# Chunks of the second image written in place by ACT and GpSimd, a new bank order, and the first load from two queues

**Profiler page.** The page is one execution under the profiler, slowest core; times in us unless marked ns, Lnnn a source line. Parts: engine busy times, 40 slices in busy tenths (PEclk is TensorE's granted clock), DMA queues, the critical chain, the costliest instruction groups (busy, mean ns, idle before and its releaser), DMA issues.

```text
span 474.7 us, 18162 instructions; the slowest of 8 cores (471.1 to 474.7 us)
## 1 busy us (share of the span) xinstructions
PE 418.8 (88%) x8136; PEld 374.7 (79%) x8136; DVE 325.2 (68%) x499; ACT 271.4 (57%) x426; POOL 181.3 (38%) x173
## 2 busy tenths in 40 slices
PE   0189999799989898999997899989989999999996
PEld 0088898667779896777997799867769997777896
DVE  3588977878877766786764444677886766777443
ACT  1096544578866567885421233567885555888221
POOL 1017898735533335442220454314551112454000
PEclk9999999989999999999999999999999999999999
DMA  7958983010000777001976400000000212000022
GB/s 186 297 117 172 198 177 112 1 21 3 5 3 23 159 160 182 16 3 35 244 183 153 104 3 1 2 1 3 4 3 3 53 37 54 3 3 4 18 54 69
DMA packets 42237, 34.03 MB, mean 72 GB/s; under 512 B 33952, under 2 KB 37808, under 8 KB 42160
## 3 DMA queue, kind: packets, MB, share of 16 engines
q1 hardware_dynamic: 42160, 32.88, 30.3%
HBM read 13.01 MB, written 6.42 MB: 41 GB/s over the span
## 4 chain that ended last, share of the span: by engine, by line
PE 53%; DVE 13%; ACT 11%; POOL 6%; DMA 4%; issue 4%; SPq 4%; DVEq 0%; ACTq 0%; POOLq 0%
PE PS L546 8%; PE PS L606 7%; PE PS L674 6%; POOL R L1486 6%; ACT zr L951 5%; PE PS L697 5%; PE PS L659 3%; PE PS L553 3%; DMA out<-O 3%; PE PS L631 3%; PE PS L590 2%; DVE R L1262 2%; PE PS L571 2%; PE PS L668 2%; PE PS L587 2%
## 5 line engine op out<-in xcount | busy, mean ns | idle before, releaser
L1486 POOL TENSOR_TENSOR R<-zr,R 128x672 f16<-128x672 f32 x52 | 76.0, 1462 | 87.7 <-DVE R L1262 87.7
L1084 DVE TENSOR_TENSOR Y<-PS,Y 128x768 f16<-128x768 f32 x56 | 53.6, 958 | 21.0 <-ACT Y L959 21.0
L546 PE MATMUL PS<-w,xs 128*128 128x192 f16 (+2 forms) x840 | 60.5, 230 | 6.6 <-DVE O L1290 1.8
L546 PEld LDWEIGHTS PS<-w,xs 128*128 128x128 f16 x840 | 58.2, 98 | 8.2 <-issue 5.7
L951 ACT ACTIVATE zr<-PS,b1s 128x448 f32<-128x448 f32 x112 | 54.4, 537 | 12.1 <-PE PS L606 5.2
L606 PE MATMUL PS<-zr,m1w 64*128 64x336 f16 x672 | 58.6, 307 | 2.3 <-ACT zr L951 1.9
L1084 DVE TENSOR_TENSOR I<-PS,I 112x896 f16<-112x896 f32 x32 | 34.9, 1090 | 35.3 <-ACT I L972 35.2
L972 ACT CAST I<-PS 112x896 f16<-112x896 f32 x32 | 29.0, 905 | 51.9 <-PE PS L674 51.9
L1254 DVE SCALAR_TENSOR_TENSOR zr<-PS,scol,zr 128x672 f16<-128x672 f32 x56 | 51.2, 916 | 7.2 <-ACT zr L942 6.8
L942 ACT ACTIVATE zr<-PS,scol 128x672 f16<-128x672 f32 x56 | 45.8, 820 | 14.0 <-PE PS L590 11.5
L959 ACT CAST Y<-PS 128x768 f16<-128x768 f32 x56 | 44.7, 798 | 13.2 <-PE PS L631 11.9
(11 more groups left out here) (137 smaller groups left out, 947.1 us busy)
## 6 DMA issues: line engine op xcount, KB each, us to landing
xc<-in_x SPq DMA_DIRECT2D x28, 224.0 KB, 4.6
out<-O SPq DMA_DIRECT2D x32, 196.0 KB, 2.5
xs<-xring SPq DMA_DIRECT2D x28, 114.0 KB, 3.9
Y<-in_x SPq DMA_DIRECT2D x14, 224.0 KB, 6.6
T<-xs SPq DMA_DIRECT2D x10, 228.0 KB, 4.2
zr<-in_cw SPq DMA_DIRECT2D x2, 864.0 KB, 8.2
xp<-xring SPq DMA_DIRECT2D x28, 57.0 KB, 2.7
T<-xring SPq DMA_DIRECT2D x12, 114.0 KB, 2.4
```

The lines of the kernel that those rows point to most:

```text
L546: mm(o[:, lo * C:(hi + 1) * C], xsw[:, bass.ds((kk * ROWS + row) * WP + dx, LW)], w16[:, w0:w0 + (hi - lo + 1) * C], start=(row == 0 and d ...
L1084: return v.tensor_tensor(o, a, b_, op)
L1486: v.tensor_tensor(bands(slot, 1), rt[:, slot, :, :, :], bands(slot, 0), ALU.subtract).then_inc(S["r_lo"], 1)
```

**Timings so far.**

- time, median of 3: 476.42 us
- the profiled execution: 476.57 us, span of its slowest core 474.7 us
- PE (matmul) busy: 418.8 us (88%)
- DVE busy: 325.2 us (68%)
- ACT busy: 271.4 us (57%)
- GpSimd (POOL) busy: 181.3 us (38%)
- chain that ended last: PE 53%, DVE 13%, ACT 11%, POOL 6%, DMA 4%, SPq 4%
- PE busy in 20 to 25 us / before 20 us: 2.43 us / none
- PE busy in 250 to 260, 260 to 270, 270 to 280 us: 7.59, 8.03, 10.00 us
- transfers xs<-xring: x28, 114.0 KB each

**Computes.**

```python
def reference(x, conv_w, att_w1, att_w2, w1, w2, b1, b2):   # x: (16, 64, 112, 112) f32
    # layer 0: group norm (32 groups), then a 3x3 conv whose weights are mixed per image
    g = _gn(x)
    aw = softmax(relu(mean(g, (2, 3)) @ att_w1.T) @ att_w2.T)          # 4 experts
    x = x + einsum("bkohw,bk->bohw", conv3x3(g, conv_w), aw)
    # layer 1: group norm, one level of a dual-tree wavelet transform, two complex
    # block-diagonal products on the bands, and the inverse transform
    yl, yh = _dtcwt_fwd(_gn(x))       # filters of 13 and 19 taps along W, then along H
    r1, i1 = relu(complex_mult(yh, w1) + b1)
    yh2 = complex_mult((r1, i1), w2) + b2
    return x + _dtcwt_inv(yl, yh2)
```

**Change tried.** ACT and GpSimd write the parts of a chunk directly into xs, in two instructions of 64 partitions each instead of one of 128 (the lower half of the picture has its parts in swapped partitions, as the first image's has). The ring and its row copies go; xp and xq are copied from xs. The pair copies of a chunk are issued right behind its shifts, and the load of a later chunk behind them. GpSimd waits for each of its own low parts. In the second image the conv takes banks of both halves of the picture in turn. The column steps that PE runs ahead of the sums become 7, from 5, and DVE's chain moves with them. The first image is loaded with five transfers from the sync queue and five from ACT's queue.

```diff
+X0_LOADS = [(0, 1), (1, 3), (3, 5), (5, 6), (6, 7)]
+BANK_ORDER = [0, 1, 8, 2, 9, 3, 10, 4, 11, 5, 12, 6, 7, 13]
...
-        xring = sb("xring", [128, 2, 2, CH, WP], fp16)
...
+        def bank_rows(b, kk):
+            return bass.ds((BANK_ORDER[kk] if b else kk) * ROWS, ROWS)
+
+
+        def last_chunk(bank):
+            return NCH - 1 if bank in (NCH - 1, NCH) else min(bank % NCH + 1, NCH - 1)
...
-            def stack_rows(q):
-                for part in range(2):
-                    for f in range(2):
-                        r0 = 1 + f * HALF + q * CH
-                        sp.dma_start(xs[64 * part:64 * part + 64, r0:r0 + CH, :],
-                                     xring[64 * f:64 * f + 64, q % 2, part, :, :]).then_inc(xs_in[q % 2], 16)
-
-
             def stack_pairs(q):
                 for odd in range(2):
                     for f in range(2):
-                        m0 = (f * HALF + q * CH) // 2 + 1 - odd
+                        m0, r0 = (f * HALF + q * CH) // 2 + 1 - odd, 1 + f * HALF + q * CH + 1 - odd
                         sp.dma_start(xp[64 * odd:64 * odd + 64, m0:m0 + CH // 2, :],
-                                     xring[64 * f:64 * f + 64, q % 2, 0, 1 - odd:CH:2, :]).then_inc(xs_in[q % 2], 16)
+                                     xs[block_parts(f * NCH)[0], r0:r0 + CH - 1:2, :]).then_inc(xs_in[q % 2], 16)
 
 
             def shift_chunk(q):
@@ -404,8 +405,7 @@
                     a = (1 + f * HALF + q * CH) * WP
                     for shift in range(2):
                         sp.dma_start(xq[64 * shift:64 * shift + 64, a - shift:a - shift + CH * WP],
-                                     xring[64 * f:64 * f + 64, q % 2, 0, :, :].rearrange("p r w -> p (r w)"))\
-                          .then_inc(xq_late[q - SPLIT], 16)
+                                     xsw[block_parts(f * NCH)[0], a:a + CH * WP]).then_inc(xq_late[q - SPLIT], 16)
...
-                    for slot in range(2):
-
-                        sp.wait_ge(xs_in[slot], 128 * ((nn - 1) * XS_CHUNKS[slot] + SPLIT // 2))
+                    sp.wait_ge(S["chunk_hi"], 2 * ((nn - 1) * NCH + SPLIT))
                     for f in range(2):
                         r0 = 1 + f * HALF
-                        shifted(r0 - 1 if f == 0 else r0, r0 + SPLIT * CH, xq_in)
...
                     if e % 2:
-                        sp.wait_ge(S["chunk_lo"], (nn - 1) * NCH + q + 1)
-                        if q + 2 < NCH:
-                            load_chunk(nn, NCH + q + 2)
-                        stack_rows(q)
+                        sp.wait_ge(S["chunk_hi"], 2 * ((nn - 1) * NCH + q + 1))
                         if p == 1:
                             shift_chunk(q)
-                    if e % 2 == 0 or e == NE - 1:
                         stack_pairs(q)
+                        if q + 2 < NCH:
+                            sp.wait_ge(S["chunk_lo"], 2 * ((nn - 1) * NCH + q + 1))
+                            load_chunk(nn, NCH + q + 2)
...
+            for j, (q0, q1) in enumerate(X0_LOADS):
+                sp.dma_start(x0[0:64, q0 * CK:q1 * CK], xin[0, 0, :, q0 * CK:q1 * CK]).then_inc(x0_in[j], 16)
             sp.dma_start(k["stat"][:], A["stat"]).then_inc(S["stats_in"], 16)
-            for q in range(NCH):
-                for f in range(2):
-                    sp.dma_start(x0[64 * f:64 * f + 64, q * CK:(q + 1) * CK], xin[0, f, :, q * CK:(q + 1) * CK])\
-                      .then_inc(x0_in[q], 16)
...
+                pe.wait_ge(S["chunk_lo"], 2 * ((n - 1) * NCH + q + 1))
+                pe.wait_ge(xs_in[q % 2], (n - 1) * (64 * XS_CHUNKS[q % 2]) + 64 * (q // 2 + 1))
...
-                        if kk + 1 < NCH:
-                            chunk_in(b, kk + 1)
-                        if SPLIT <= kk + 1 < NCH:
-                            pe.wait_ge(xq_late[kk + 1 - SPLIT], 64 * b)
-                        if kk == 4:
-                            chunk_in(b, NCH - 2)
-                            chunk_in(b, NCH - 1)
+                        q = last_chunk(BANK_ORDER[kk])
+                        if q > last_chunk(BANK_ORDER[kk - 1]):
+                            chunk_in(b, q)
+                            if q >= SPLIT:
+                                pe.wait_ge(xq_late[q - SPLIT], 64 * b)
                         pe.wait_ge(S["x1_sum"], b * NCONV + kk - 1)
-                        conv_bank(kk, kk % 2)
+                        conv_bank(BANK_ORDER[kk], kk % 2)
...
-                column_step(u0, 0, 4, S1_BANKS[0], 4)
+                for s in range(4, 7):
+                    column_step(u0, 0, s, S1_BANKS[s % 4], 4)
...
-                for s in range(5, 8):
+                for s in range(7, 10):
...
-            def ring_hi(nn, q, slot, source, stacked):
+            def chunk_hi(nn, q, source):
                 act.wait_ge(S["chunk_norm"], (nn - 1) * NCH + q + 1)
-                if stacked is not None:
-
-                    act.wait_ge(xs_in[slot], ((nn - 1) * XS_CHUNKS[slot] + stacked) * 128)
-                    if q - 2 >= SPLIT:
-                        act.wait_ge(xq_late[q - 2 - SPLIT], 64 * nn)
-                copy(xring[:, slot, 0, :, 1:1 + W], source.rearrange("p (r w) -> p r w", r=CH))\
-                    .then_inc(S["chunk_hi"], 1)
+                for f in range(2):
+                    hi, r0 = block_parts(f * NCH)[0], 1 + f * HALF + q * CH
+                    copy(xs[hi, r0:r0 + CH, 1:1 + W], source[hi].rearrange("p (r w) -> p r w", r=CH)).then_inc(S["chunk_hi"], 1)
...
+            for j, (q0, q1) in enumerate(X0_LOADS):
+                act.dma_start(x0[64:128, q0 * CK:q1 * CK], xin[0, 1, :, q0 * CK:q1 * CK]).then_inc(x0_in[j], 16)
...
-                for _ in range(5):
+                for _ in range(7):
...
-            def ring_lo(nn, q, slot, source):
-                pool.wait_ge(S["chunk_hi"], (nn - 1) * NCH + q + 1)
-                v.tensor_tensor(xring[:, slot, 1, :, 1:1 + W], source.rearrange("p (r w) -> p r w", r=CH),
-                                xring[:, slot, 0, :, 1:1 + W], ALU.subtract).then_inc(S["chunk_lo"], 1)
+            def chunk_lo(nn, q, source):
+                for f in range(2):
+                    n, r0 = 2 * ((nn - 1) * NCH + q) + f + 1, 1 + f * HALF + q * CH
+                    rows, (hi, lo) = slice(r0, r0 + CH), block_parts(f * NCH)
+                    pool.wait_ge(S["chunk_hi"], n)
+                    v.tensor_tensor(xs[lo, rows, 1:1 + W], source[hi].rearrange("p (r w) -> p r w", r=CH),
+                                    xs[hi, rows, 1:1 + W], ALU.subtract).then_inc(S["chunk_lo"], 1)
+                    pool.wait_ge(S["chunk_lo"], n)
...
+                        pool.wait_ge(S["rp_lo"], (u + later) * NR + r + 1)
...
```

More of the change, by code:

```diff
@@ L276, in dynconv_dtcwt_kernel @@
         xq_late = [ctx.enter_context(nc.semaphore(f"xq_late{q}")) for q in range(SPLIT, NCH)]
-        x0_in = [ctx.enter_context(nc.semaphore(f"x0_in{q}")) for q in range(NCH)]
+        x0_in = [ctx.enter_context(nc.semaphore(f"x0_in{j}")) for j in range(len(X0_LOADS))]
         o_out = [ctx.enter_context(nc.semaphore(f"o_out{s}")) for s in range(2)]
@@ L355, in first_loads_of @@
                     if nn > 1:
-                        sp.wait_ge(S["chunk_lo"], (nn - 1) * NCH - 1 + q)
+                        sp.wait_ge(S["chunk_lo"], 2 * ((nn - 1) * NCH - 1 + q))
                     load_chunk(n, q)
@@ L428, in first_chunks_shifted @@
                 def first_chunks_shifted():
-                    for slot in range(2):
-                        sp.wait_ge(xs_in[slot], 128 * ((nn - 1) * XS_CHUNKS[slot] + SPLIT // 2))
+                    sp.wait_ge(S["chunk_hi"], 2 * ((nn - 1) * NCH + SPLIT))
                     for f in range(2):
                         r0 = 1 + f * HALF
-                        shifted(r0 - 1 if f == 0 else r0, r0 + SPLIT * CH, xq_in)
+                        shifted(r0 - 1 if f == 0 else r0, r0 + SPLIT * CH, xq_in, block_parts(f * NCH)[0])
                     shifted(H + 1, H + 2, xq_in)
@@ L785, in chunk_in @@
             def chunk_in(n, q):
-                pe.wait_ge(xs_in[q % 2], (n - 1) * (128 * XS_CHUNKS[q % 2]) + 128 * (q // 2 + 1))
+                pe.wait_ge(S["chunk_lo"], 2 * ((n - 1) * NCH + q + 1))
+                pe.wait_ge(xs_in[q % 2], (n - 1) * (64 * XS_CHUNKS[q % 2]) + 64 * (q // 2 + 1))
             def first_image_bank(kk):
@@ L870, in image @@
                 i.then_inc(S["group_sums"], 1)
-                for s in range(8, NS1):
+                for s in range(10, NS1):
                     column_step(u0, 0, s, S1_BANKS[s % 4], 4)
@@ L922, in conv @@
                 act.wait_ge(S["conv_done"], b * NCONV + kk + 1)
-                hi = copy(x1[:, 0, :, bass.ds(kk * ROWS, ROWS)], PS[0:W, 6 + slot, :].rearrange("p (r c) -> p c r", r=ROWS))
+                hi = copy(x1[:, 0, :, bank_rows(b, kk)], PS[0:W, 6 + slot, :].rearrange("p (r c) -> p c r", r=ROWS))
                 if last:
@@ L1019, in inverse @@
```

(20 more changed lines are left out.)

**After the run.** Run time went up by 1.2%.

The kernel after takes 482.7 us (482.65 us as the median, 481.46 to 482.73) against 476.4 us: slower, ratio 1.012 (95% interval 1.0098 to 1.0143). The forecast was 473.2 us. The times of kernels are medians of the runs in which neither die ran slower than the other at a lower clock.

What follows compares the result with a forecast made beforehand. PE was busy 88% of the span, so only its waits could be won or lost. 476.4 - 4.5 (turn) + 2.8 (first half's inverse) - 1.5 (start) = 473.2 us, column steps 0; range 470.0 to 476.2.

Steps and rivals of the forecast that it cites:

- the turn from the first image to the second: Stretch where PE waits for DVE's O, pair copies and a late bank sum: 3.7 us and about 1 us more won, -4.5.
- The two GpSimd instructions take 1.83 us each and make RP 1.9 us later; +2.8 us: First image, first half's inverse: RP stands behind both; one step about 1.9 us later, the one two steps on partly so.
- The inverse of the second half has room on GpSimd and ACT: Inverse stage of image one's second half: these engines have room there, so no loss was counted.
- the change issues a chunk's copies in one piece: Sync queue at the turn: with the 28 row copies removed, this was part of the 3.7 us taken as won.
- about 1 us of gain: At the turn: slower inverse steps and the wait for small weights ahead of the first bank, about 1 us won.
- 3.7 us of PE's waits at the turn are won: Turn to the second image: PE's waits of 1.8 us (DVE's O), 1.0 us (pair copies) and 0.9 us (late bank sum) go.
- The start: -1.5 us, from two queues and larger loads: Start of the kernel: transfers bound it; loads start sooner in larger pieces, moving everything up to the first conv banks, -1.5.
- The column steps: 0: Two column steps moved ahead of the sums change only the order on PE and DVE, 0 us.
- The way to a slower kernel that the forecast named: First half: DVE delayed every chunk, 7.6 us, against 4.5 won at the turn, nothing at start: 479.5 us; slower 0.10.

**Why the prediction was wrong.**

**The cause.** The change made the kernel 6.2 us slower, mainly because GpSimd's low part of a chunk of the second image (8 rows of each half of the picture) became two instructions over 64 partitions, 3.73 us instead of 1.83 us, in a queue where the RP part stands behind it (the low part of a filter of the inverse, made from the buffer lt; DVE fills lt anew only when GpSimd has read it, and then goes on with what PE waits for). With that splitting put alone into the kernel before, it took 483.7 us instead of 476.3 us. With the RP part moved ahead of the chunk on ACT and GpSimd, and nothing else, the changed kernel took 475.3 us instead of 482.7 us. The second cause is the load of a later chunk, moved behind eight copies on the sync queue: put back alone, 480.1 us. With both mended (and the column steps as before) the kernel took 472.7 us.

**Where the forecast and the result part.** The forecast of 473.2 us was 9.5 us too low. 5.6 us of that lie at the turn from the first image to the second: forecast as -4.5 us, it came to +1.1 us (+3.3 in the inverse of the second half, +0.1 in the bank behind it, -2.3 in the conv). 2.3 us lie in the inverse of the first half, forecast as +2.8 us and measured as +5.1 us. Small stages add 0.9 us, and 0.6 us is not found in the stages.

**"The two GpSimd instructions take 1.83 us each and make RP 1.9 us later; +2.8 us": right in mechanism, mis-sized.** They took 3.73 us together, and DVE's two waits grew from 1.42 and 2.12 us to 3.46 and 3.85 us. The forecast counted the second wait "partly", about 0.9 us; it grew by 1.7 us, the two by 3.8 us together. The stage grew by 5.1 us, from 37.8 to 42.9 us. The rest is the clock, which the forecast left out: after the new waits PE ran at 1.2 GHz for 3.4 us or more on every core, against none in this stage before. With the load put back in its place, the waits were the same and two cores kept the full clock: they took 41.3 us for the stage, and the five with 3.4 us at 1.2 GHz took 42.7 to 42.8 us. So the waits cost about 3.5 us and the clock about 1.4 us. The Trainium skill, in "GPSIMD Engine Reference", section "Architecture", says that each of the eight cores of GpSimd owns 16 fixed partitions; the trace agrees: half the partitions took as long as all of them, 1.87 us (one of the two) against 1.83 us.

**"The inverse of the second half has room on GpSimd and ACT": the step that failed.** The engines had room, but the sync queue's order made a new wait. The prediction read "the change issues a chunk's copies in one piece" as a relief; it put the next load behind the four shifts, the four pair copies and a wait for the low part. The last chunk's load was issued at 246.25 us on core 0; with only the load put back it went out at 241.02 us on that core. DVE waited 3.85 us for it, and the inverse steps behind it slipped. The stretch lost 3.3 us (28.1 to 31.5 us) where the forecast had about 1 us of gain (its parts, 3.7 and about 1 us, make 4.7 us; it wrote 4.5). Putting the load back gave 28.3 us. The late load is not the only way to lose here: with the load in its old place and the ring kept, splitting GpSimd's part alone also took the stretch to 31.5 us, where ACT waited up to 5.8 us for a slot of its ring.

**"3.7 us of PE's waits at the turn are won": the waits went, but the sum was read on one core.** The slowest core before, core 2, took 44.6 us for the second conv; the median of the eight was 42.6 us. All took 40.3 us after. So the typical core gained 2.3 us. The trace of one core told which waits exist, and not what they are worth: those between the conv's banks sum to 3.7 us on core 2 and to 0.9 to 2.7 us on the others. Nor was the new bank order what ended them in this kernel: with the banks in plain order the conv took the same 40.3 us. Whether the missing row copies ended them or the later start of the conv stays open: with GpSimd's part split in the kernel before, which keeps the row copies and also starts the conv late, six of eight cores took 40.3 or 40.4 us.

**"The start: -1.5 us, from two queues and larger loads": right.** The first bank starts at 29.8 instead of 31.3 us, and DVE's moments end at 17.67 instead of 19.19 us. The new loads were not tried alone, but every kernel that had them started its first bank at 29.6 to 30.0 us, and the splitting alone, without them, at 31.5 us.

**"The column steps: 0": right as a sum.** The stretches up to the shift sums grew by 1.1 and 0.8 us, and the mixing behind gave back 0.3 and 0.8 us; with 5 steps again the kernel took 481.3 us, which the intervals do not tell apart from 482.7 us, and the mixing took back 0.5 and 0.8 us.

**The way to a slower kernel that the forecast named** (the GpSimd and ACT pieces delay DVE at every chunk, nothing won at the start, 479.5 us) had GpSimd's pieces right and the rest wrong: DVE waited at two chunks of four, the start did win, the 4.5 us at the turn were not won, and the late load was missing. ACT's second copy was not needed for the loss, since the splitting on GpSimd alone made it.

Counted in stages: -1.5 (start), -0.2 (first conv), +1.1 (column steps), -0.3 (mixing), +5.1 (inverse of the first half), +0.3 (mixing of the second half), +3.3 (its inverse), +0.1 (first bank of the second image), -2.3 (the rest of its conv), and about 0 behind, which is +5.6 us by the medians over the cores, against 6.2 us in time.

**What to carry to other kernels.**

When an operation is cut into pieces by partition, count each piece at full price, and then ask what stands behind it in the same queue: here 1.9 us per chunk on an engine that was busy 38% of the span cost 5.1 us in one stage, and putting the short, urgent part ahead of the long one gave back 7.3 us, 1.5 us of which the kernel before had been losing already. A transfer that feeds the next step belongs ahead of copies whose result is wanted much later; removing issues from a queue doesn't help if the one that matters moves to the end of what is left. Size a wait by the median of all cores before adding it to a sum.

**What the runs showed of the hardware.**

GpSimd's subtraction over 64 x 896 took 1.87 us and over 128 x 896 1.83 us. ACT's copy behaved alike: two over 64 x 896 took 1.92 us, one over 128 x 896 took 0.95 us.

A DVE instruction on SBUF operands can be held by a running GpSimd instruction. Timelines of DVE and of GpSimd in the kernel after:

```profile
235.59 2.09 DVE L1151 TENSOR_SCALAR wc<-cw_last,sm 128x576 f32<-128x576 f32 x1
...
233.62 3.74 POOL L1485 TENSOR_TENSOR xs<-xc,xs 64x896 f16<-64x896 f32 x2 [10.11 <-ACT xs L976]
```

The same instruction took 0.52 us before, where GpSimd was idle; here it started at 235.59 us, while GpSimd was at work, and ended at 237.68 us, 0.3 us behind GpSimd's at 237.36 us. The Trainium skill, in "SBUF — State Buffer", section "SBUF: two separate sides", says that GpSimd and DVE instructions in a two-port mode or with two SBUF inputs share one pair of ports, an exclusive lock held for a whole instruction by whichever starts first. The trace agrees with a hold until GpSimd ends. It cost little: with the load in its old place the same instruction still took 2.09 us, and the stretch took 28.3 us against 28.1 us before.

On core 0 of the kernel after, PE worked 4.58 us in the 8 us from 158 to 166 us, in pieces, and ran at 1.2 GHz from 165.0 to 168.4 us. The fall costs time behind the waits: about 1.4 us for 3.4 us at 1.2 GHz. It did not come every time, since two cores of the kernel with the load put back had the same waits and kept 2.4 GHz, and no core had it in this stage once RP was moved ahead and the waits were gone.
